# Weight preparation, node pass and buffer places at the seams of a five-stage graph kernel

**Trace summary.** How to read it: one execution, slowest core, us unless ns; L and a number is a source line. 1 busy time by engine, 2 the same in 40 slices (tenths; PEclk the granted TensorE clock), 3 DMA queues, 4 the chain that set the end, 5 groups by cost and what they waited for, 6 DMA issues and landing times. The chain is left out here.

```text
span 3612.3 us, 52770 instructions
## 1 busy us (share of the span) xinstructions
PE 2815.2 (78%) x11920; PEld 1620.4 (45%) x11920; DVE 2973.7 (82%) x10375; ACT 2048.4 (57%) x4359; POOL 2506.3 (69%) x2378
## 2 busy tenths in 40 slices
PE   6888888655558888878999999999996556565564
PEld 3566666222225555543444444444443333333332
DVE  8899998999988999987999899998997555555554
ACT  4677777555545555553555555555554555555553
POOL 7666664444456777767777777777774777777775
PEclk8999999888889999989999999999998566666665
DMA  6777776787878999993232333333331212212221
GB/s 186 241 239 246 239 250 221 237 279 262 270 266 277 330 328 336 337 294 105 87 93 88 93 98 100 102 102 102 102 103 51 47 47 47 47 47 48 47 47 32
DMA packets 486330, 584.60 MB, mean 162 GB/s; under 512 B 153659, under 2 KB 261555, under 8 KB 486019
## 3 DMA queue, kind: packets, MB, share of 16 engines
q1 hardware_dynamic: 407619, 444.78, 38.6%
q0 software_dynamic: 78400, 136.45, 12.3%
HBM read 339.55 MB, written 259.65 MB: 166 GB/s over the span
## 5 line engine op out<-in xcount | busy, mean ns | idle before, releaser
L541 POOL DMA_INDIRECT arena<-mem_h,idx x588 | 672.2, 1143 | 204.0 <-issue 177.4
L1142 ACT ACTIVATE arena<-bank 128x512 f32<-128x512 f32 (+3 forms) x686 | 382.6, 577 | 534.2 <-PE bank L1576 157.8
L547 POOL DMA_INDIRECT mem_h<-arena,sidx x392 | 401.6, 1025 | 343.3 <-DMA arena<-mem_h1e 172.9
L541 POOL DMA_INDIRECT arena<-in_xt,idx x392 | 398.7, 1017 | 191.4 <-issue 116.0
L1357 PE MATMUL bank<-ident,arena 128*128 128x128 f32 x1764 | 315.9, 314 | 240.1 <-ACT arena L1312 203.0
L541 POOL DMA_INDIRECT arena<-out_x,arena x392 | 394.4, 1006 | 125.1 <-issue 123.3
L1357 PEld LDWEIGHTS bank<-ident,arena 128*128 128x128 f32 x1764 | 235.1, 161 | 404.4 <-ACT arena L1312 236.3
L1367 PE MATMUL bank<-W,arena 128*128 128x128 f32 x1960 | 404.4, 319 | 0.0
L1367 PEld LDWEIGHTS bank<-W,arena 128*128 128x128 f32 x1960 | 315.6, 219 | 51.0 <-issue 50.3
L911 DVE SCALAR_TENSOR_TENSOR arena<-arena 128x512 f32<-128x512 f32 (+1 forms) x490 | 310.2, 681 | 22.1 <-ACT arena L1142 19.6
L547 POOL DMA_INDIRECT out_x<-arena,sidx x196 | 215.8, 1101 | 96.5 <-issue 58.2
(11 more groups left out here) (238 smaller groups left out, 7090.6 us busy)
## 6 DMA issues: line engine op xcount, KB each, us to landing
mem_h<-arena SPq DMA_DIRECT2D x196, 256.0 KB, 5.4
arena<-mem_x2n SPq DMA_DIRECT2D x196, 256.0 KB, 4.4
out_x<-arena SPq DMA_DIRECT2D x196, 256.0 KB
arena<-mem_gates SPq DMA_DIRECT2D x147, 256.0 KB
arena<-in_x SPq DMA_DIRECT2D x98, 256.0 KB
mem_x2n<-arena SPq DMA_DIRECT2D x98, 256.0 KB
arena<-mem_h1e SPq DMA_DIRECT2D x98, 256.0 KB, 4.5
mem_h2n<-arena SPq DMA_DIRECT2D x98, 256.0 KB
```

The source lines that it names most:

```text
L541: pool.indirect_dma_start(out=dst[:, t, :], out_offset=None, in_=table, in_offset=bass.IndirectOffsetOnAxis(ap=index[:, t:t + 1], axis=0), ...
L547: pool.indirect_dma_start(out=table, out_offset=bass.IndirectOffsetOnAxis(ap=index[:, t:t + 1], axis=0), in_=src[:, t, :], in_offset=None, ...
L1142: nc.scalar.activation(dst, src, func, **kw).then_inc(done.sem, 1)
```

**Old kernel.**

| stretch, us from the start | stage | PE busy | DVE busy | ACT busy | POOL busy | granted clock | DMA share | GB/s |
|---|---|---|---|---|---|---|---|---|
| 120 to 700 | mostly one | 491.84 | 534.92 | 422.96 | 349.21 | 0.94 | 0.72 | 241 |
| 700 to 800 | two | 60.47 | 92.04 | 54.62 | 43.79 | 0.88 | 0.83 | 275 |
| 1250 to 1550 | three | 255.39 | 276.60 | 175.64 | 227.84 | 0.94 | 1.02 | 333 |
| 1600 to 1650 | seam of three and four | 22.52 | 23.44 | 11.87 | 30.04 | 0.73 | 0.56 | 167 |
| 1700 to 2600 | four | 879.53 | 829.70 | 485.49 | 710.64 | 0.99 | 0.31 | 97 |
| 2760 to 2800 | seam of four and five | 11.94 | 18.87 | 13.82 | 13.13 | 0.64 | 0.10 | 33 |
| 2800 to 3600 | five | 467.24 | 452.75 | 439.94 | 603.54 | 0.62 | 0.20 | 46 |

**Task.**

```python
h = relu(layernorm(x)); x = x + relu(segment_sum(h[src], dst) @ W0 + b0)
h = relu(layernorm(x)); u = h + segment_sum(h[src], dst)
x = x + h @ Wres + bres + relu(u @ W1 + b1) @ W2 + b2
h = relu(layernorm(x))
q, k, v = (typed_proj(h, W, b, node_type) for W, b in ((Wq, bq), (Wk, bk), (Wv, bv)))
# per edge: att = sum(q[dst] * (k[src] @ rel_att[etype])) * rel_pri[etype] / sqrt(16), in 8 heads
#           msg = v[src] @ rel_msg[etype]; a softmax over the edges of each dst; aggr = their sum
out = typed_proj(gelu(aggr), W_upd, b_upd, node_type) + h
x = x + layernorm(out) * gamma[node_type] + beta[node_type]
h = relu(layernorm(x)) @ W3
# layer four: e = exp(clip(leaky_relu(h[src] @ a1 + h[dst] @ a0), -2, 2)), a softmax over equal src,
#             the sum of h[dst] goes to row src
```

**Change tried.** On VectorE the split of the type tables into bf16 parts (`third`, `split(tb...)`) moves from behind stage two to behind stage one. The scaling of `Ra` and the subtractions on `Wq` to `Rm` move behind the sweep of stage three, ahead of its `second_done`. In stage three the places of nearly all parts on all engines are changed: the node pass comes later against the edge pass, the edge row loads come first on SyncE, and the scatter of `h2` comes earlier on GpSimd (5.387 for 7.658). Buffers that stage four's and stage five's loads fill get places that the stage before doesn't use. So SyncE and GpSimd no longer stop at `second_done` and SyncE no longer at `third_done`; they wait for single signals. On VectorE the first `l3_next` comes ahead of `third_done`, and TensorE waits for `weights` of 3 before stage four.

```diff
+        edge_rec = sb("edge_rec", [P, 2, T, 6], I32); gcol = sb("gcol", [P, 2, T]); gidx = sb("gidx", [P, 2, 8], I32)
+        same3 = ...; place3 = ...; place4 = ...; sidx3 = ...      (were views of the arena at 0)
...
+        third_low = room[0]                       # behind ohn, the last view of stage three
...
         room[0] = 0
-        hs2 = ...; hd2 = ...; x2r = ...; tyb = ...; ohT = ...; eb = ...; gateh = ...; gate2 = ...
         sT = view([P, K, G]); dT = view([P, K, G])
...
         n_out = Norm("n_out")
+        room[0] = max(room[0], third_low)
+        hs2 = ...; hd2 = ...; x2r = ...; tyb = ...; ohT = ...; eb = ...; gateh = ...; gate2 = ...
...
@@ SyncE
-            sweep(NGE, [(2, 0, load_b), (1, 0.1, load_hd), (1, 0.498, load_gate1), (1, 1.524, load_x1e),
-                        (1, 3.524, store_x2e), (2, 3.722, store_x3)])
-            second_done(sp)
+            sweep(NGE, [(1, 0, load_x1e), (1, 0.161, load_gate1), (2, 0.919, load_b), (1, 1.066, load_hd),
+                        (1, 3.901, store_x2e), (2, 3.969, store_x3)])
+            need(sp, E1["eh"], NGE - 1)
+            need(sp, E1["z"], NGE - 1)
+            need(sp, E1["row"], NGE - 1)
+            sp.wait_ge(Q["tyout"].sem, 16 * (1 + KK))
...
             def load_x2e(g):
                 need(sp, E2["row"], g - 3)
+                if g == 0:
+                    all_landed(sp, x2e_out, NGE)
...
             sp.wait_ge(Q["sent"].sem, 32)
-            third_done(sp)
+            all_landed(sp, rec_scat, NGE)
...
@@ GpSimd
-            sweep(NGE, [(1, 0, gathers1), (1, 7.658, scatter_h2)])
-            second_done(pool)
+            sweep(NGE, [(1, 0, gathers1), (1, 5.387, scatter_h2)])
+            all_landed(pool, h2_scat, NGE)
...
             def scatter_x3(g):
                 need(pool, E2["twice"], g)
+                if g == 0:
+                    all_landed(pool, x3_out, NGN)
...
@@ VectorE, behind stage one
+            own = Own(dve, own_dve["p1"])
+            row9 = rownof[0:KK, :]
+            dve.wait_ge(in_rest, N_REST)
+            ...                                    # third, four small steps
+            split(tb[:], tbp[:], tbr[:], tparts[:], third)
             dve.wait_ge(Q["hist"].sem, NT)
-            own = Own(dve, own_dve["p1"])
             own.step(nc.vector.tensor_copy(table[:], bank[:, 5, 0:NHI]))
...
@@ VectorE, behind stage two
-            row9 = ...; dve.wait_ge(in_rest, N_REST); ...; split(tb[:], tbp[:], tbr[:], tparts[:], third)
             dve.wait_ge(prep["pri"].sem, 1)
             own.step(nc.vector.tensor_scalar(pric[:], bank[:, 0, 0:K], 1.0 / DK ** 0.5, None, ALU.mult))
-            for r in range(K):
-                own.step(nc.vector.tensor_scalar(Ra[:, r, :], Ra[:, r, :], pric[:, r:r + 1], None, ALU.mult))
-            for W in (Wq, Wk, Wv, Wu, Ra, Rm):
-                for k in range(1, K):
-                    last = nc.vector.tensor_tensor(out=W[:, k, :], in0=W[:, k, :], in1=W[:, 0, :], op=ALU.subtract)
-            own.step(last)
...
@@ VectorE, stage three
-            sweep(NGE, [(1, 0, l1_sum), (2, 0.18, b_mid), (2, 0.351, b_shift), (1, 0.891, l1_rows),
-                        (1, 1.13, l1_stats2), (1, 1.217, l1_shift2), (2, 1.312, b_rows)])
+            sweep(NGE, [(1, 0, l1_sum), (2, 0.621, b_mid), (2, 0.915, b_shift), (1, 1.268, l1_rows),
+                        (1, 1.448, l1_stats2), (1, 1.69, l1_shift2), (2, 2.227, b_rows)])
+            ...                                    # the two loops on Ra, Wq to Rm
             second_done(dve)
...
@@ VectorE, between stages four and five
-            third_done(dve)
...
+            l3_next(0, 0)
+            third_done(dve)
             nc.vector.memset(agg[:, 1, :], 0.0)
             nc.vector.memset(den3[:, 1, :], 0.0).then_inc(weights, 1)
             dve.wait_ge(weights, 4)
-            l3_next(0, 0)
...
@@ ScalarE, stage three
-            sweep(NGE, [(1, 0, l1_turned), (2, 0.556, b_std), (1, 0.558, l1_hidden), (2, 0.699, b_norm),
-                        (1, 1.403, l1_std2), (1, 1.573, l1_norm2)])
+            sweep(NGE, [(1, 0, l1_turned), (2, 0.429, b_std), (1, 0.447, l1_hidden), (2, 0.607, b_norm),
+                        (1, 1.214, l1_std2), (1, 1.949, l1_norm2)])
...
@@ TensorE, stage three
-            sweep(NGE, [(1, 0, l1_turnd), (1, 0.265, l1_turn), (2, 0.272, b_bias), (1, 0.8, l1_hidden),
-                        (1, 1.216, l1_rows), (2, 1.623, b_gb)])
+            sweep(NGE, [(1, 0, l1_turn), (1, 0.255, l1_turnd), (2, 0.634, b_bias), (1, 0.845, l1_hidden),
+                        (1, 1.226, l1_rows), (2, 2.201, b_gb)])
             second_done(pe)
+            pe.wait_ge(weights, 3)
```

More of the change, by code:

```diff
@@ L162, in gnn @@
         sentinel = sb("sentinel", [1, 2], I32)
+        edge_rec = sb("edge_rec", [P, 2, T, 6], I32); gcol = sb("gcol", [P, 2, T]); gidx = sb("gidx", [P, 2, 8], I32)
+        same3 = sb("same3", [P, 2, T]); place3 = sb("place3", [P, 2, T]); place4 = sb("place4", [P, 2, T]); sidx3 = sb("sidx3", [P, 2, T], I32)
         ends = sb("ends", [P, NT, 2], I32); posi = sb("posi", [P, NT], I32)
-        ROOM = 42312
+        ROOM = 42200
         arena = sb("arena", [P, ROOM])
@@ L234, in gnn @@
         room[0] = 0
-        hs2 = view([P, 4, T, D]); hd2 = view([P, 5, T, D]); x2r = view([P, 3, T, D])
-        tyb = view([P, 3, 2, G]); ohT = view([KK, 3, 2, G], BF16); eb = view([P, 3, G], I32)
-        gateh = view([H, 3, G + 1]); gate2 = view([P, 3, G])
         sT = view([P, K, G]); dT = view([P, K, G])
@@ L244, in gnn @@
         n_out = Norm("n_out")
+        room[0] = max(room[0], third_low)
+        hs2 = view([P, 4, T, D]); hd2 = view([P, 5, T, D]); x2r = view([P, 3, T, D])
+        tyb = view([P, 3, 2, G]); ohT = view([KK, 3, 2, G], BF16); eb = view([P, 3, G], I32)
+        gateh = view([H, 3, G + 1]); gate2 = view([P, 3, G])
         room[0] = 0
-        edge_rec = view([P, 2, T, 6], I32); gcol = view([P, 2, T]); gidx = view([P, 2, 8], I32)
         xs = view([P, 2, T, D]); xd = view([P, 2, T, D]); hs = view([P, 2, T, D]); hd = view([P, 2, T, D])
@@ L253, in gnn @@
         sc3 = view([P, G]); ex = view([P, 2, G]); hE = view([P, G]); den3 = view([1, 2, G])
-        same3 = view([P, 2, T]); place3 = view([P, 2, T]); place4 = view([P, 2, T]); sidx3 = view([P, 2, T], I32)
         rd3 = view([P, T])
@@ L772, in _ @@
                         (2, 6.754, a_rows), (1, 7.154, l0_shift2)])
+            own = Own(dve, own_dve["p1"])
+            row9 = rownof[0:KK, :]
+            dve.wait_ge(in_rest, N_REST)
+            nc.vector.tensor_scalar(third[:, 0:1], row9, float(K), None, ALU.is_ge)
+            own.step(nc.vector.tensor_scalar(third[:, 2:3], row9, float(2 * K), None, ALU.is_ge))
+            own.step(nc.vector.tensor_tensor(out=third[:, 1:2], in0=third[:, 0:1], in1=third[:, 2:3], op=ALU.subtract))
+            own.step(nc.vector.tensor_scalar(third[:, 0:1], row9, float(K), None, ALU.is_lt))
+            split(tb[:], tbp[:], tbr[:], tparts[:], third)
             dve.wait_ge(Q["hist"].sem, NT)
-            own = Own(dve, own_dve["p1"])
             own.step(nc.vector.tensor_copy(table[:], bank[:, 5, 0:NHI]))
@@ L902, in b_rows @@
                   .then_inc(B2["x3"].sem, 1)
-            sweep(NGE, [(1, 0, l1_sum), (2, 0.18, b_mid), (2, 0.351, b_shift), (1, 0.891, l1_rows),
-                        (1, 1.13, l1_stats2), (1, 1.217, l1_shift2), (2, 1.312, b_rows)])
+            sweep(NGE, [(1, 0, l1_sum), (2, 0.621, b_mid), (2, 0.915, b_shift), (1, 1.268, l1_rows),
+                        (1, 1.448, l1_stats2), (1, 1.69, l1_shift2), (2, 2.227, b_rows)])
+            for r in range(K):
+                last = nc.vector.tensor_scalar(Ra[:, r, :], Ra[:, r, :], pric[:, r:r + 1], None, ALU.mult)
+            own.step(last)
+            for W in (Wq, Wk, Wv, Wu, Ra, Rm):
+                for k in range(1, K):
+                    last = nc.vector.tensor_tensor(out=W[:, k, :], in0=W[:, k, :], in1=W[:, 0, :], op=ALU.subtract)
+            own.step(last)
             second_done(dve)
```

**After the run.** Change in run time: -0.17%.

The kernel after takes 3604.91 us (median of 22 runs, 3595.75 to 3614.91), the kernel before 3611.35 us beside it (median of 22). The ratio is 0.9983, with a 95% interval of 0.9975 to 0.9991: 6.1 us faster, between 3.3 and 9.0. The profiled execution has a span of 3606.9 us, 5.4 less than the 3612.3 of before. A single execution varies by some 5 us in stages whose code is the same in both, so the span alone proves little; the seams are read instead.

The account below looks back on a forecast made before the run. In stage three VectorE (276.60 of 300 us) and the DMA engines (share 1.02) were taken as full, so gains come from waits and seams. The terms 2 - 5 - 4.4 - 4 = -11.4 us gave 3596 us, range 3581 to 3607.

Parts of the forecast that it names:

- faster was the right side: Whole kernel: faster than before, chance 0.64, against 0.28 for within 0.2% and 0.08 for slower.
- under 0.2%: Whole kernel: time within 0.2% of the kernel before, chance 0.28.
- The price of preparing the weights elsewhere: End of stage one and seam of two and three: split costs about 8.6 us, gather replaces shorter preparation, 2 us lost.
- the seam of stages three and four: Last edge group ahead of one more node group, SyncE's loads before the gathers: 5 us won, an estimate.
- the time until TensorE can use it: Start of stage three: from the first gather, near 1070.6, an estimated 10 us, so the stage begins near 1081.
- the seam of four and five: GpSimd's 5.88 us idle shrink to about 1.5 us of landing, indices being made earlier: 4.4 us won.
- the loops on the weights are free at the end of stage three: Seam of three and four: the loops fall into VectorE's 4.33 us of waiting for the scatters, so cost nothing.
- stage three's 4 us: Inside stage three: the new order wins only waits such as VectorE's for TensorE, 4.4 us in 32 groups; 4 counted.
- SyncE's loads go out before the gathers instead of beside them: Seam of three and four: loads precede the gathers; with the last edge group's earlier pass, 5 us won.
- the 9 us: Stage three and the seam behind it: 4 us from waits inside the stage and 5 us at the seam.
- The slower outcome that I feared: Stage three: node loads wait for `b_rows`, 0.4 us in each of 49 groups, 19.6 us lost, 3619 us; slower 0.08.
- the other terms: The wins besides the weights' price: 5 us seam three and four, 4.4 seam four and five, 4 inside stage three.

**Why the prediction was right and wrong.**

The time, 3604.9 us, lies in the range of 3581 to 3607, and faster was the right side. But the gain is 6.1 us where 11.4 were summed up, and by under 0.2%, to which I had given 0.28. That the time fell into the range says little: the range reached up to 3607, almost to the 3607.2 us that the kernel before was taken to need.

Two steps failed. The price of preparing the weights elsewhere was put at 2 us and was 3.5 in the trace and more in the timed runs. And the seam of stages three and four, which was to win 5 us, lost 6.8 in the trace.

**The main cause of the outcome: the split's new place.** The change holds parts that win and one that gives most of it back. With the new order of stage three and the new places and waits, but the weights prepared where they were, the kernel was 16.6 us faster than before (11.6 to 21.3; 12.8 by the medians). With all of the change but the split of the type tables put back behind stage two, it was 17.3 us faster (12.3 to 22.4; 13.1 by the medians). With the split behind stage one, as the change has it, 6.1 (3.3 to 9.0; 6.4 by the medians) are left. The trace shows the loss: behind stage one the split delays the sort by 8.6 us in full (0.60 us from the last node addition to the table copy become 9.18), and at the seam of stages two and three it gives back only 1.6 (11.45 us of waiting with the split there, 9.86 without), since the first gather is under way there in any case. By these traces the move of the split costs 7.0 us.

**Right in mechanism, too small in size: the price of the moved weights.** I said that 8.6 us go behind stage one and that the first gather then, and not VectorE, sets the start of stage three; 2 us net lost. The trace has 8.58 lost and, for split and loops together, 5.11 won: 3.5 net lost. What ends TensorE's wait there is a gather, as forecast; the mis-sized term is the time until TensorE can use it, put at 10 us and measured as 11.70. In the timed runs the price is larger: with order, places and waits new, the weights' move takes the gain from 16.6 to 6.1 us (12.8 to 6.4 by the medians). With the rest of the kernel as before, the same move cost nothing that can be measured (from 4.3 us faster to 1.8 slower): its trace lost 8.59 us behind stage one and won 8.95 at the start of stage three, where a direct load of edge rows ended TensorE's wait and not the gather. I didn't draw the other half: that leaving the split where it stood, and moving only the loops, would win 3.5 in the trace (14.97 to 11.45); the timed runs don't resolve that part (17.3 against 16.6).

**Right in mechanism, too large by 0.9: the seam of four and five.** I took 4.4 us off the 5.88 us in which GpSimd stood idle between the last scatter and the first gather; 3.48 came off. The landing of the last scatter took the 1.5 us that I gave it, as VectorE's memset, which it releases, starts 1.48 us after the scatter's issue. The missed term is the 0.92 us between that and the gather: GpSimd's idle time was 2.40 us. Why GpSimd starts later than VectorE the trace doesn't show.

**Right: the loops on the weights are free at the end of stage three.** VectorE runs them from 1625.63 to 1628.9, and TensorE starts stage four at 1637.60, released by a gather.

**Wrong: the seam of three and four, 5 us, and the way in which stage three's 4 us come.** The claims were that VectorE's waits at the row addition turn into time, that the last edge group passes ahead of one more node group, and that SyncE's loads go out before the gathers instead of beside them. From TensorE's start of stage three to the 44th of its 49 edge sums 460.74 us pass instead of 468.46: 7.7 won. From there to the sixth group's scan of weighted values in stage four it is 232.26 instead of 225.49: 6.8 lost. So of the 9 us one came in the trace. In single steps:

- VectorE's wait at the row addition did go (4.4 to 0.5 us for 32 groups), but a group got only 0.05 us shorter (414.74 to 412.83 for 38 groups). The slower outcome that I feared, 0.4 us more in each group for node loads, didn't come. VectorE's busy time in 300 us of the stage rose from 276.60 to 279.19, so it was all but full and stayed so.
- The order won where I hadn't looked: to the sixth edge sum the stage takes 5.8 us less (53.72 to 47.91). Before, VectorE stood 2.61 us at a reciprocal of the node pass (L657), waiting for ScalarE with the second sum behind it; in the new order the second sum comes 6.4 us after the first and not 8.8. The third comes 7.7 us after the second and not 10.7.
- 3.6 us of that go back at the end: the first gather of stage four comes 81.85 us after the 44th sum instead of 78.23. All four kernels with the new order have 81.9 to 84.8 there, the four with the old one 78.2 to 79.1. That it is node work put off to the end is my reading of the order and was not tested by itself.
- The loads don't go out before the gathers of stage four. SyncE issues the last x3 stores until 1626.95, its first load at 1627.12, the first gather is at 1627.30; from there to TensorE's start it is 10.30 us, as before (10.37).
- From TensorE's start of stage four to the sixth scan 140.11 us pass instead of 136.89, 3.2 lost. Most of that goes with a lower granted clock, by the rows in the last section. It comes with the new buffer places and not with the order: with the places alone it is 139.30, with the order alone 137.24.

**What stays open.** Traces and timed runs don't say the same of where the time went. The trace has 1.0 us of the 9 that were summed up for stage three and the seam behind it. But with the new order, places and waits, and the weights prepared where they were, the timed gain is 16.6 us, so by the timed runs the other terms, 13.4 us in sum, were not too large, and the price of the weights is the step that failed most. In general the timed gains are larger than the sums over the seams for all kernels with the new order or the new places: 6.1 against 1.0 for the change, 11.2 against a loss of 1.4 with the order alone, 7.6 against a loss of 2.8 with the places alone. With the weights alone they agree (1.1 and 0.0). A part of this is that a trace is of one execution: those of the order alone and of the places alone are the slowest of these kernels' runs, 6.1 and 9.8 us above their medians, where that of before is 2.7 above its own. The rest lies outside the seams, where one execution varies by several us: up to the last node addition of stage one, whose code is the same in all kernels but for buffer addresses, the eight traces take from 624.6 to 629.6 us, and the 49 groups of the sort, likewise the same code, from 434.1 to 440.6. So one trace of each can't place it.

The timed runs also make the order alone worth 11.2 us (6.9 to 15.5), and the order in the finished kernel 2.5, which is not clear of noise; in the traces it is the other way, as from TensorE's start of stage three to the first gather of stage four the order alone loses 1.4 us and wins 10.5 in the finished kernel (553.04 to 542.59). That was not resolved. One thing in the traces points the way of the timed runs, at 1.6 us: with the weights moved, TensorE starts stage three 9.86 us after the last index row with the new order and 8.26 with the old one. With the new order it turns the gathered rows first and waits for the gather, with the old one for a direct load.

**What to carry to other kernels.**

Work that has to be done between two stages belongs into the seam whose wait it fits under. Ask of each seam what ends its wait and what is in flight: here 8.6 us of VectorE cost 1.6 beside a gather in the trace and 8.6 where the next stage follows at once. A new order is read at the start and the end of its stage, not only in the middle, where the busiest engine had 0.05 us per group to give; here the start won 5.8 us and the end paid 3.6. When one trace and many timed runs disagree, as here, compare the profiled execution with the median of its kernel before the difference is explained. And when one part makes another transfer the last to land, whoever waits for all of them has to be looked at again: the new order alone had GpSimd wait 5.33 us instead of 2.81 until its waits were narrowed.

**What the runs showed of the hardware.**

TensorE's granted clock at the start of stage four differed between the two kernels. The timeline of TensorE at the start of stage four, before: the first two rows are transposes behind waits, L1517 the products with Wk for the first and second group.

```profile
1635.82 1.08 PE L1357 MATMUL bank<-ident,arena 128*128 128x128 f32 x4 [17.55 <-DMA arena<-mem_h,idx]
1638.56 1.11 PE L1357 MATMUL bank<-ident,arena 128*128 128x128 f32 x4 [1.66 <-DMA arena<-mem_h,idx]
1639.47 3.71 PE L1517 MATMUL bank<-arena,Wk 128*128 128x512 f32 x6
...
1659.46 2.85 PE L1517 MATMUL bank<-arena,Wk 128*128 128x512 f32 x6
```

The same rows after:

```profile
1637.60 1.08 PE L1366 MATMUL bank<-ident,arena 128*128 128x128 f32 x4 [14.11 <-DMA arena<-mem_h,idx]
1640.95 1.11 PE L1366 MATMUL bank<-ident,arena 128*128 128x128 f32 x4 [2.27 <-DMA arena<-mem_h,idx]
1641.86 4.83 PE L1527 MATMUL bank<-arena,Wk 128*128 128x512 f32 x6
...
1662.95 4.54 PE L1527 MATMUL bank<-arena,Wk 128*128 128x512 f32 x6
```

And busy time by stretch, after (PE, PEld, DVE, ACT, POOL; then granted clock, DMA share, GB/s):

```profile
1637.60:1662.00 24.40, 20.94 (x52) 9.04 (x53) 10.00 (x15) 5.99 (x9) 18.98 (x18) 0.83 0.18 55
1662.00:1692.00 30.00, 30.00 (x99) 14.24 (x99) 25.60 (x44) 13.00 (x20) 24.21 (x20) 0.94 0.27 81
```

Before, the same two stretches (from 1635.8 and 1660 on) have a granted clock of 0.88 and 1.00:

```profile
1635.80:1660.00 24.20, 21.33 (x57) 9.46 (x58) 11.51 (x17) 6.54 (x10) 19.21 (x17) 0.88 0.13 39
1660.00:1690.00 30.00, 30.00 (x102) 14.03 (x101) 27.18 (x41) 15.09 (x23) 23.90 (x21) 1.00 0.33 103
```

After, the gather for the second transposes ended a wait of 2.27 us and not 1.66, and by its duration TensorE ran more of the first product at the lower level of 1.2 GHz (4.83 us instead of 3.71; at a granted clock of 1.00 such a product takes 2.85). The second group's product, after 20.94 us of work in a stretch of 24.40, took 4.54 us instead of 2.85, by its duration most of it at 1.2 GHz where before it ran at 2.4, though TensorE's wait shortly ahead of it was the same (1.09 and 1.08 us). Together the two products take 2.8 us longer, beside the 3.2 us that the start of stage four lost. The traces of the other kernels bear on this: in the second stretch, taken 24.4 to 54.4 us after TensorE's start, the granted clock is 0.94 in four of the five kernels with the new places, which need 139.3 to 140.8 us from that start to the sixth scan. It is 1.00 in the three without them, which need 136.9 to 137.2, and in the fifth, the change with the old order, which needs 138.8. So at least 1.5 us of that kernel's start do not come with this fall of the clock. That the clock is the cause in the others is read from rows; no run changed it by itself. The Trainium skill, in "TensorE: Matmul & The Clock Gate", section "What's actually happening", has the clock throttled by default and released by activity, between just these two levels; the slow first product agrees with it, as the engine had been idle for 14.11 us before its first transposes. Why the clock was lower again at the second group stays open.
